# Recurrence of a gated delta rule: state additions, base halves and block sums in another order

### What is the reference?

```python
def step(St, inp):
    kt, qt, vt, at, bt = inp
    Sk = jnp.einsum('bhij,bhj->bhi', St, kt)
    err = Sk - vt
    Sn = at[..., None] * St - (bt[..., None] * err)[..., None] * kt[:, :, None, :]
    ot = jnp.einsum('bhij,bhj->bhi', Sn, qt)
    return (Sn, ot)
S0 = jnp.zeros((Bb, H, DV, DQK), x.dtype)
_, outs = jax.lax.scan(step, S0, (tfirst(k), tfirst(q), tfirst(v), tfirst(a), beta.transpose(1, 0, 2)))
```

### What was edited?

In odd steps no quarter of the state is added any more: the even step adds quarters 0 and 1 inside its solve (behind positions 5 and 6), 2 behind the turn into `Eh` and 3 behind `Es`. `bases` forms both halves before `queries` in the odd step. `start_sums` makes one block a step: in the even step that of the next odd one, ahead of the decay, and in the odd step that of the next even one. The factors `r` of two blocks are turned at the end of each odd step, one into `Eb` (PSUM), one into the new `rS` (SBUF); before, each step turned one.

```diff
--- before.py
+++ after.py
@@ -742,6 +742,7 @@
         base = sb("base", [P, BATCH, H, 2 * C])
         y = sb("y", [P, 2, 2, W2])
         Nb = sb("Nb", [P, W2])
+        rS = sb("rS", [P, W2])
         qs = sb("qs", [P, 2, W2])
         o = sb("o", [P, BATCH, H, C])
         Eh = sb("Eh", [P, 2, BATCH, BL, H])
@@ -845,10 +846,13 @@
         def _(pool):
             TT = nc.gpsimd.tensor_tensor
 
-            def start_sums(i, s, t):
-
-                t = s + t
+            def start_sums(i, t):
+
+
                 slot, blk = t // NBL % 2, t % NBL
+                if blk == 0:
+                    pool.wait_ge(tab_in[slot], (i + t // SPAN) * 16 + 16)
+                pool.wait_ge(older_done, done(i * SPAN + t - 2))
                 par = t % 2
                 out = y[:, par].rearrange("p e (t g) -> p g e t", g=BH)
                 values = y[:, par, 0].rearrange("p (t g) -> p g t", g=BH)
@@ -915,19 +919,14 @@
                     final = last and s == SPAN - 1
                     if not final:
                         rescale(i, s)
+                    if s % 2 == 0:
+                        start_sums(i, s + 1)
                     if not (last and s >= NBL):
                         decay_state(i, s)
                     outputs(i, s)
                     if s % 2 and not final:
-                        t = s + 1
-                        if t % NBL == 0:
-                            pool.wait_ge(tab_in[t // NBL % 2], (i + t // SPAN) * 16 + 16)
                         pool.wait_ge(base_read, (i * NBL + s // 2) * 2 + 2)
-                        pool.wait_ge(older_done, done(n - 1))
-                        pool.wait_ge(k_loaded, done(n))
-                        start_sums(i, s, 1)
-                        pool.wait_ge(older_done, done(n))
-                        start_sums(i, s, 2)
+                        start_sums(i, s + 1)
                     if not (last and s >= NBL):
                         for_state(i, s)
 
@@ -939,8 +938,7 @@
             pool.sem_inc(o_done, 2)
             for slot in range(2):
                 pool.wait_ge(tab_in[slot], 16)
-            start_sums(0, -1, 1)
-            start_sums(0, -1, 2)
+            start_sums(0, 0)
             with pool.Fori(0, TURNS - 1) as i:
                 turn(i, False)
             turn(TURNS - 1, True)
@@ -1128,9 +1126,8 @@
                 if not skip:
                     pe.wait_ge(kq_in[k % 2][b], (i + k // 2) * 16 + 16)
                     bases(j, k, b, 0)
+                    bases(j, k, b, 1)
                 queries(i, s)
-                if not skip:
-                    bases(j, k, b, 1)
                 if not final:
                     older_keys(i, s)
                 turn_rows(i, s)
@@ -1173,13 +1170,17 @@
                 part = ST[:, b].rearrange("p (g q) i -> p q g i", q=QD)[:, q]
                 TT(part, part, Wb[:, q].rearrange("p (g i) -> p g i", g=QD), ALU.add).then_inc(st_added, 1)
 
+            def r_of(s):
+
+                return (Eb[:, 1], rS[:])[s % 2].rearrange("p (t i) -> p t i", t=BL)
+
             def turn_r(i, s):
 
                 slot, blk = s // NBL % 2, s % NBL
                 if blk == 0:
                     dve.wait_ge(tab_in[slot], (i + s // SPAN) * 16 + 16)
                 r = tabt[:, slot, :, C + blk * BL:C + (blk + 1) * BL].rearrange("p g t -> p t g")
-                return link.put(nc.vector.transpose(Eb[:, 1].rearrange("p (t i) -> p t i", t=BL), r))
+                return link.put(nc.vector.transpose(r_of(s), r))
 
             def solve(i, s, r_ready, between):
 
@@ -1187,7 +1188,7 @@
                 slot, blk = s // NBL % 2, s % NBL
                 N = Nb[:].rearrange("p (t i) -> p t i", t=BL)
                 E = Eb[:, 0].rearrange("p (t i) -> p t i", t=BL)
-                rL = Eb[:, 1].rearrange("p (t i) -> p t i", t=BL)
+                rL = r_of(s)
                 g = own[:, slot, blk * BL * BL:(blk + 1) * BL * BL].rearrange("p (t u) -> p t u", t=BL)
 
                 def error(t):
@@ -1222,38 +1223,41 @@
                 n = i * SPAN + s
                 j = i * NBL + s // 2
                 b = 0 if s // 2 % 2 else 1
+                update = s % 2 == 0 and not skip
                 if s % NBL == 0:
                     dve.wait_ge(small_in[s // NBL % 2], i * (16 * SMALL) + 16 * SMALL)
                 dve.wait_ge(eh_ready, done(n - 1))
                 dve.wait_ge(k_ready, done(n))
                 nc.vector.transpose(Nb[:], Kb[:, 0:W2]).then_inc(k_loaded, 1)
                 dve.wait_ge(k_loaded, done(n))
-                between = {}
-                if s % 2 and not skip:
-                    between = {0: lambda: add_state(j, 2, b), 1: lambda: add_state(j, 3, b)}
-                e = solve(i, s, r_ready, between)
+
+                def first_add():
+                    dve.wait_ge(decayed, done(n - 1))
+                    add_state(j, 0, b)
+
+                e = solve(i, s, r_ready[s % 2], {5: first_add, 6: lambda: add_state(j, 1, b)} if update else {})
                 link.hold(e)
                 if not skip:
                     dve.wait_ge(ehs_done, done(n - 2))
                 nc.vector.transpose(Eh[:, s % 2].rearrange("p b t h -> p t b h"), Eb[:, 0].rearrange("p (t b h) -> p t b h", t=BL, b=BATCH)).then_inc(eh_ready, 1)
-                if s % 2 == 0 and not skip:
-                    dve.wait_ge(decayed, done(n - 1))
-                    add_state(j, 0, b)
-                r_next = None if final else turn_r(i, s + 1)
+                if update:
+                    add_state(j, 2, b)
+                if s % 2 and not final:
+                    r_ready[0] = turn_r(i, s + 1)
                 dve.wait_ge(t_ready, done(n))
                 dve.wait_ge(lagq_done, done(n - 1))
                 dve.wait_ge(rescaled, done(n - 1))
                 TT(Es[:, s % 2].rearrange("p b i -> p (b i)"), Tb[:, 0:W2], phir[:, s // NBL % 2, s % NBL].rearrange("p b i -> p (b i)"), ALU.mult).then_inc(es_ready, 1)
-                if s % 2 == 0 and not skip:
-                    add_state(j, 1, b)
-                return r_next
-
-            def turn(i, last, r_ready):
+                if update:
+                    add_state(j, 3, b)
+                if s % 2 and not final:
+                    r_ready[1] = turn_r(i, s + 2)
+
+            def turn(i, last):
+                r_ready = [0, 0]
                 for s in range(SPAN):
-                    skip = last and s >= SPAN - 2
-                    r_ready = step(i, s, r_ready, skip, last and s == SPAN - 1)
+                    step(i, s, r_ready, last and s >= SPAN - 2, last and s == SPAN - 1)
                 link.restart()
-                return 0
 
             for x in (k_loaded, eh_ready, es_ready):
                 dve.sem_inc(x, 3)
@@ -1261,10 +1265,11 @@
             nc.vector.memset(prod[:], 0.0).then_inc(zeroed, 1)
             dve.wait_ge(zeroed, ZEROED)
             turn_r(0, 0)
+            turn_r(0, 1)
             link.restart()
             with dve.Fori(0, TURNS - 1) as i:
-                turn(i, False, 0)
-            turn(TURNS - 1, True, 0)
+                turn(i, False)
+            turn(TURNS - 1, True)
 
 
 def ffn_and_output(nc, io, scratch):
```

### What did one profiled run look like?

The page is one execution under the profiler, slowest core; times in us unless marked ns, Lnnn a source line. Parts: engine busy times, 40 slices in busy tenths (PEclk is TensorE's granted clock), DMA queues, the critical chain, the costliest instruction groups (busy, mean ns, idle before and its releaser), DMA issues. The chain is left out here.

```text
span 5851.2 us, 104353 instructions
## 1 busy us (share of the span) xinstructions
PE 4801.0 (82%) x31348; PEld 3534.5 (60%) x31348; DVE 3935.1 (67%) x10759; ACT 2071.8 (35%) x3423; POOL 2105.1 (36%) x3081
## 2 busy tenths in 40 slices
PE   2678778777738888888888888888859999999998
PEld 1244334334337777777777777777746666666666
DVE  3588888888848888888888888888833333333334
ACT  2567666676712222222222222222221333223331
POOL 0100000000047887878878787787820000000000
PEclk9889889888869999999999999999979999999999
DMA  0377776777755545555455554555530111001100
GB/s 29 113 159 154 142 146 159 148 140 156 156 137 155 157 148 164 156 155 157 148 164 153 158 157 147 165 156 155 158 129 22 44 44 44 13 31 43 44 29 4
DMA packets 903614, 693.29 MB, mean 118 GB/s; under 512 B 741776, under 2 KB 798240, under 8 KB 894752
## 3 DMA queue, kind: packets, MB, share of 16 engines
q1 hardware_dynamic: 903456, 691.22, 44.1%
HBM read 440.93 MB, written 250.13 MB: 118 GB/s over the span
## 5 line engine op out<-in xcount | busy, mean ns | idle before, releaser
L426 PE MATMUL pj<-xnT,w 128*128 128x512 f32 x2048 | 893.1, 596 | 26.8 <-DMA hmask<-in_mask 16.4
L648 DVE SCALAR_TENSOR_TENSOR acc<-raw,ph,acc 128x2048 f32<-128x2048 f32 x288 | 671.7, 2351 | 109.4 <-ACT acc L528 102.4
L426 PEld LDWEIGHTS pj<-xnT,w 128*128 128x128 f32 x2048 | 390.6, 192 | 508.5 <-issue 470.4
L888 POOL TENSOR_TENSOR ST<-ST,dect 128x1024 f32<-128x1024 f32 x252 | 595.1, 2362 | 271.2 <-DMA dect<-scr_dec 271.2
L1197 DVE SCALAR_TENSOR_TENSOR Nb<-Eb,own,Nb 128x32 f32<-128x32 f32 x2560 | 571.7, 248 | 63.5
L1194 DVE SCALAR_TENSOR_TENSOR Eb<-Nb,own,Eb 128x32 f32<-128x32 f32 x2048 | 510.9, 249 | 18.1
L935 POOL MEMSET Es<- 128x512 f32 x1 | 0.5, 525 | 1450.7 <-POOLq L254 1450.7
L1101 PE MATMUL Wb<-kq,ST 128*128 128x64 f32 x4064 | 481.9, 272 | 1.1 <-DMA kq<-scr_kqw 1.1
L1101 PEld LDWEIGHTS Wb<-kq,ST 128*128 128x128 f32 x4064 | 474.2, 192 | 1.3 <-issue 1.3
L440 PE MATMUL pg<-kqs 128*32 128x128 f32 (+1 forms) x4160 | 189.7, 349 | 322.2 <-ACT gsb L480 316.8
L961 ACT ACTIVATE Erow<-Tb 128x256 f32<-128x256 f32 x256 | 98.4, 384 | 923.1 <-DVE Es L1246 923.1
(11 more groups left out here) (231 smaller groups left out, 9891.2 us busy)
## 6 DMA issues: line engine op xcount, KB each, us to landing
dect<-scr_dec SPq DMA_DIRECT2D x252, 512.0 KB, 3.9
scr_tab<-tabs SPq DMA_DIRECT2D x32, 3328.0 KB, 16.5
tabt<-scr_tab SPq DMA_DIRECT2D x64, 1664.0 KB, 8.0
scr_kqw<-kqs SPq DMA_DIRECT2D x32, 2080.0 KB, 12.3
kq<-scr_kqw SPq DMA_DIRECT2D x129, 512.0 KB, 6.2
prod<-scr_gram SPq DMA_DIRECT2D x2064, 9.0 KB
phir<-scr_phi SPq DMA_DIRECT2D x64, 512.0 KB
scr_o<-o SPq DMA_DIRECT2D x128, 256.0 KB, 2.2
```

Source lines behind the costliest of these rows:

```text
L426: last = nc.tensor.matmul(pj[:, n], w[:, hh, k, ORDER[j]], xnT[:, k, t0:t0 + NT], start=(k == 0), stop=(k == KT - 1))
L648: ins = STT(out, raw[:, slot, k:k + SEQ], ph[:, hh, TAPS * which + k:TAPS * which + k + 1], out, ALU.mult, ALU.add)
L888: TT(part, part, dect[:, half], ALU.mult).then_inc(decayed, 1)
```

### How fast was the old version?

| | before |
|---|---|
| median (lowest to highest) of 3 runs | 5859.92 us (5857.15 to 5867.79) |
| profiled execution's own time / its span | 5852.96 us / 5851.2 us |
| busy over the span: PE, PEld, DVE, ACT, POOL | 82%, 60%, 67%, 35%, 36% |
| first and last `Nb<-Kb` turn, 256 of them | 1700.9 us, 4289.4 us |
| busy from 2000 to 4300 us: PE, DVE, ACT, POOL | 1927, 1909, 501, 1829 of 2300 us |
| granted clock of TensorE from 2000 to 4300 us | 0.94 |
| `Nb<-Kb` turns from 3001 us on, starts | 3001.21, 3010.32, 3020.70, 3029.66, 3041.82 us |

### Faster or slower?

The edit cost 1.6% of the run time.

The changed kernel took 5951.98 us (median of 4 runs, 5947.34 to 5959.87), the kernel before 5858.53 us (4 runs, 5855.38 to 5867.79): ratio 1.0158, 95% interval 1.0141 to 1.0176. It is slower by 93 us, and the prediction had it about as fast as before, 5838 to 5866 us. The profiled execution has a span of 5958.1 us; the one of the kernel before has 5851.2 us. From its page: busy times, and the groups of the error operations, of the additions to the state (the answer to the earlier trace rows) and of GpSimd's scaled errors `EhS`.

What follows compares the result with a forecast made beforehand. The prediction took the round of GpSimd and the load queue, 21.05 + 19.56 = 40.61 us per four steps, as the bound, unchanged by the change. Only about 4 us at the ends were saved: 5860 - 4 = 5856 us, range 5838 to 5866.

Steps and rivals of the forecast that it cites:

- GpSimd and the load queue set the rate: Recurrence, every four steps: 21.05 us from GpSimd's store to its decay plus 19.56 us on to the next store, 40.61 us.
- the change removes nothing from this loop: Round of GpSimd and load queue, 40.61 us per four steps: same GpSimd work between decay and output, only reordered.
- its gain on the chain: VectorE solve, TensorE, next solve: shortened by 1 us or so per pair of steps, turning into longer GpSimd wait.
- the estimated 1 us or so: Chain of VectorE and TensorE: estimated saving per pair of steps, from additions moved, one turn less and earlier sums.
- the moved sums end before the factors land: GpSimd's wait for decay factors: rescaling about 2.4 us and moved sums 2.3 us end near 3027.2, before 3029.70.
- The named way to slower: GpSimd's moved sums hold the decay up by 2.3 us in each of 62 rounds: about 6000 us; slower 0.07.
- a longer wait of GpSimd: Recurrence: the gain of VectorE and TensorE turns into longer GpSimd waiting, leaving only about 4 us at the ends.
- 4 us are saved at the ends of the recurrence: Both ends: one block of sums less before the first step, some steps without the queue's loads, about 4 us.

### Why was the prediction wrong?

**The cause of the 93 us.** An operation that VectorE does eight times in each odd step took 574 ns in the mean and not 248, because one of its inputs was moved to SBUF, where GpSimd holds it up. The change turns the factors `r` of two blocks at once and keeps those for odd steps in `rS`, which lies in SBUF; before, they always lay in `Eb`, in PSUM. The error operation of the solve reads `Nb`, in SBUF, and the factor. With both inputs in SBUF it waits in most cases for a GpSimd operation that is under way: started 0.11 us behind GpSimd's decay (its scaling of half of the state, 2.36 us long) it lasted 2.30 us and ended with it, and with GpSimd idle it took 0.25 us. Between 2000 and 4200 us 220 such operations began with GpSimd idle and took 255 ns in the mean and 261 at most; 616 began with GpSimd at work and took 686 ns in the mean and up to 2389. Of the 113 among these that began during a decay, 110 ended within 0.15 us of its end. Not every operation of GpSimd holds them up: of 131 that began while it wrote outputs, 98 took 260 ns or less; why is open. A long hold of this kind is what the Trainium skill describes ("SBUF — State Buffer", section "Who interferes with whom"): "A DVE instruction with two SBUF inputs contends with a GpSimd instruction that reads SBUF". The trace agrees for the decays, with the 110 of 113 above.

The mean over 2000 to 4300 us is 574 ns against 248: eight operations in each of two odd steps make 5.2 us in four steps. VectorE's busy time bears it out: of four steps it was busy 83.0% of 40.6 us = 33.7 us before and 92.3% of 42.2 us = 38.9 us after. Four steps took 1.6 us more and not 5.2, since the chain of VectorE and TensorE had room: TensorE had waited 154.9 us of the stretch for GpSimd's sums, 2.7 us in four steps, and the changed order shortens the chain as well, by some 1.5 us in four steps as shown below. That would leave 1.0 us, so this part of the account is an estimate. The recurrence has 64 times four steps, and 64 times 1.6 us make about 100: in the profiled executions it ran 100 us longer from its first step to its last (2688.4 us against 2588.4), and the medians of all runs lie 93 us apart.

Put alone into the kernel before, the two-block turn cost 63 us (5931 us). Taken out of the changed kernel, with all else kept, it gave back 28 us of the 93 (5924 us), because another limit then took its place, told below; with that one removed too, the kernel took 5867 us.

**What the prediction said, point by point.**

- *That GpSimd and the load queue set the rate, and not the chain of VectorE and TensorE* (decay waits for factors, which stand in the queue behind the loads that start with GpSimd's output, 40.6 us in all). Right for the kernel before. With nothing changed but the place of one load of factors in the queue, it took 5766 us, against 5868. The prediction counts two decays between the decay that waits and the output; with the waiting one the gapless part holds three, and its 19.6 us are measured and do not hang on the count.
- *That the change removes nothing from this loop and that its gain on the chain is therefore lost.* Right as to the order of the work. With the changed order, one-block turns and TensorE's idle time filled, the kernel took 5866.6 us against 5869.8 for the one before; with the factors issued early as well 5648.6 us, 117 us below the kernel before with early factors. Four undisturbed steps took 37.3 us and 38.8 us in these two, so 1.5 us in each of 64 times, some 96 us, is the order's, or 0.75 us a pair of steps, somewhat less than the estimated 1 us or so; the rest may be the filled idle time, which the kernel before was not given. The gain was there and could not show.
- *That the moved sums end before the factors land.* Right: in the changed kernel the decay still waits 3.3 us behind them. The named way to slower, with 6000 us, did not happen.
- *That a longer wait of GpSimd is all that comes of the change.* This is the step that failed: the term for VectorE's extra time was nothing, and it measured 2.6 us in each odd step. The prediction took the work of the solve as given and counted the turns only by their number, one less in even steps. Where the turned factors were put was in the diff and was not costed. The round of GpSimd was taken to be free of VectorE; it needs the turned errors (`Eh`) of every step, and with the solve 2.6 us longer in odd steps it waited 2.27 us for it in the middle of the part that had no gap, and that part took 22.2 us and not 19.6.
- *That 4 us are saved at the ends of the recurrence.* No run shows this term by itself.

**A second limit behind the first.** With the one-block turns put back and all else changed, the kernel took 5924 us, still 56 us above the one before. There every error operation took 248 ns again. What was left came with TensorE's granted clock, for which the prediction had no term either: odd steps are so short then that TensorE has no slack in them, and when the clock stands at its lower level (0.51 in one such stretch, 1.2 GHz) the 32 base products take 6.9 us, not 3.7, and the step 13.5 us, not 8.6. It fell behind even steps in which TensorE had idled 1.24 and 0.60 us for VectorE, but only 31 of 123 odd steps were hit, and like idle time stood ahead of the others; what singles out a step is open. That the idle time matters is shown by filling it: products that nobody reads brought the 5924 us to 5867, and the 5843 us with early factors to 5649; with the latter the clock was 0.99 between 2000 and 4200 us, not 0.92. The Trainium skill ("TensorE: Matmul & The Clock Gate", section "Part 1: The HAM clock gate") says that the throttled state is the default and activity releases it. The trace agrees: more activity, and 0.99 in place of 0.92. In the changed kernel as timed this limit does not show: between 2000 and 4300 us its clock was 0.96, before 0.94, and TensorE waited 374 us for `Eh`, so it had slack in both kinds of step. Whether the slow stretches cost it anything was not tried: no run fills the idle time and keeps the two-block turn.

### What carries over to other kernels?

Before a VectorE operand moves from PSUM to SBUF, look at the operation's other input and at what GpSimd does meanwhile: two inputs in SBUF can tie a 250 ns operation to GpSimd operations ten times as long. When a round over a queue sets the rate, faster engines in its slack gain nothing, and it is worth looking for a load that waits behind others it does not need; here one such load was worth 102 us by itself. And a step made so short that TensorE has no slack left has to be read at both levels of its clock.

### What was not expected of the hardware?

- VectorE's `scalar_tensor_tensor` on 128x32 with both tensor inputs in SBUF took 248 to 2389 ns when it began beside a busy GpSimd, and at most 261 ns beside an idle one; with one input in PSUM 244 to 257 ns in either case. GpSimd's operations kept their length (its decay 2355 ns, before 2362 ns): the short VectorE operations did not hold them up measurably.
- Idle times of 1.24 and 0.60 us in a step in which TensorE was otherwise busy came before a fall of its clock from 2.4 to 1.2 GHz, though not each time: 31 of 123 odd steps were hit. Six more 128x128 products in each even step, 1.06 and 0.61 us by their rows, raised the granted clock between 2000 and 4200 us from 0.92 to 0.99 with early factors, and from 0.92 to 0.96 with late ones.
